# Another order for the tail of a group in an eight-phase attention kernel

## The chip, the cores and the metric

The kernel runs on one core of one Trainium2 chip. Time is device time in microseconds. Before the change three runs took 2131.72, 2135.64 and 2136.29 us, so the median is 2135.64 us.

TensorE does the matrix products and the transposes, VectorE and ScalarE drain PSUM and do the elementwise work, GpSimd does elementwise work on SBUF, and SyncE issues the loads. Each engine works through its own list of instructions in order and waits on semaphores that the others raise.

## The reference

Four small transformer layers run one after the other on x of shape (16, 128, 256), with a context of shape (16, 128, 192). All is float32. The heart of three of them is attention with 16 heads of 64:

```python
def _attn(x, ctx, Wq, Wk, Wv, Wo, bo):
    q = (x @ Wq).reshape(b, n, HEADS, DHEAD)
    k = (ctx @ Wk).reshape(b, m, HEADS, DHEAD)
    v = (ctx @ Wv).reshape(b, m, HEADS, DHEAD)
    sim = jnp.einsum('bihd,bjhd->bhij', q, k) * scale
    attn = jax.nn.softmax(sim, axis=-1)
    out = jnp.einsum('bhij,bjhd->bihd', attn, v).reshape(b, n, INNER)
    return out @ Wo + bo
h = _ln(x, g1, be1)
x = _attn(h, h, Wq1, Wk1, Wv1, Wo1, bo1) + x        # self attention
h = _ln(x, g2, be2)
x = _attn(h, context, Wq2, Wk2, Wv2, Wo2, bo2) + x  # cross attention
h = _ln(x, g3, be3)
y = h @ Wp + bp
x = a * jax.nn.gelu(gate, approximate=False) @ W2 + b2 + x
```

Layer 1 is a cross attention with 8 heads of 256 and a norm behind it, and layer 2 is one cross attention with a norm ahead of it.

## The kernel before

The layers are cut into eight **phases** (`KIND`): self, cross, feed-forward, l1, cross, self, cross, feed-forward, numbered 0 to 7. x stays in SBUF. Each phase goes over the 16 batches in 8 **groups** of two (g0 to g7); g1 to g5 are one loop body, g0, g6 and g7 are written out. The five attention phases are 0, 1, 4, 5 and 6, and only their body `attention` is changed, on ScalarE, VectorE and TensorE. GpSimd's body stays as it is.

A group has 16 heads for each of two batches. Its scores fill eight PSUM banks' worth, the **quads** 0 to 7 (one bank `psS[i % 4]` each). For a quad VectorE takes the negated row maxima (L947), ScalarE makes four exponentials with their sums, each followed by a read of its accumulator (L610), VectorE makes the reciprocals of the sums (`reciprocals`, L956), GpSimd multiplies the quad by them (`normalise`, L510, tile `Pr`), and TensorE transposes the result (L1317, `turn_probabilities`). VectorE copies that out (L961), and TensorE weighs the values with it (L1401).

Work is shifted against itself. While a group is computed, TensorE also projects the q, k and v of the group after it, in 12 **pieces** in the two banks `psG` (L1279 to L1281, three products of high and low parts for each product), and makes its first four quads of scores. Quads 0 to 3 of the next group are therefore exponentiated in the **tail** of this group, and their `normalise` and transposes are the first things of the next group: transpose 0, transpose 1, piece 0, transpose 2, piece 1, transpose 3.

The tail also prepares the group after the next: TensorE transposes its normed x, one batch at a time (**X0**, **X1**, L1291, from `Z`), and in a cross phase its context (**C0**, **C1**, L1299, from `cRaw`). ScalarE rounds what was transposed to a high part (L583 for x, L594 for context), and VectorE makes the low part (L912 and L915 for x, L927 for context). Each of these uses one of the two `psG` banks in turn, which comes free with VectorE's low part. The last piece of the tail is the **merge** with the output weights, one for each batch (**M0**, **M1**): 24 products of 128x256 into `psO[b]`, after which VectorE adds the residual (L972, tile `X`).

`tail_order` writes the order of all these by hand, and the three engines follow it. The wait that decides when a bank is free is `bank_free`: piece 0 of the next group waits until all uses of bank 0 by this group, C0 among them, are drained.

In g6 (`left == 1`) the tail also rounds two chunks of the next phase's weights on ScalarE (`round_chunk`, L572, or L569 and L570 for a chunk that is stacked), and VectorE makes their low parts (`low_chunk`, L1212, tiles `WAl`, `WAh`).

Of the kernel before, what the change touches and what calls it, by code (L numbers as in the profile page):

```python
# [139 lines left out]
def tail_order(nxt):  # L140

    if not nxt:
        return ["M0", "M1"]
    return ["X0", "M0", "X1", "C0", "M1", "C1"] if KIND[nxt[0]] == CROSS else ["X0", "M0", "X1", "M1"]


def ring_places(order):
# [68 lines left out]
def build(nc, t, out):  # L218
    with ExitStack() as ctx:
# [150 lines left out]
        def wa_due(ph, chunks):  # L370
            return before(A_CHUNKS, ph) + chunks
# [188 lines left out]
        def _(act):  # L560
# [45 lines left out]
            def exps(ph, g, i, scores):  # L606
                qb = quads_before(ph, g)
                act.wait_ge(max_ready, qb + i + 1)
                for h in range(4):
                    ins = act.activation(Pr[:, i % 4, h * P:(h + 1) * P], scores[:, h * P:(h + 1) * P], ACT.Exp,  # L610
                                         bias=negmax[:, i % 4, h:h + 1], accum_out=esum[:, i % 4, h:h + 1])
                ins.then_inc(exp_done, 1)
# [46 lines left out]
            def attention(ph, g, left):  # L659
                ub, proj, nxt = uses_before(ph, g), projected(ph, g, left), prepared(ph, g, left)  # L660
                p0 = 12 if proj else 0
                for u in range(2):
                    if proj:
                        drain_q(proj[0], u, ub + 2 * u)
                        drain_k(u, ub + 2 * u + 1)
                    if opens(g):
                        round_b(ph, u)
                    if left == 0 and attends(ph + 1):
                        if u == 0:
                            act.wait_ge(g_full, uses_before(ph, g))  # L670
                        round_chunk(ph + 1, 4 + u)
                round_o(ph, g, 0)
                round_o(ph, g, 1)
                exps(ph, g, 4, psS[0])
                exps(ph, g, 5, psS[1])
                if proj:
                    drain_q(proj[0], 2, ub + 4)
                exps(ph, g, 6, psS[2])
                exps(ph, g, 7, psS[3])
                if proj:  # L680
                    drain_k(3, ub + 7)
                    drain_v(proj[0], 0, ub + 9)
                if left == 1:
                    act.wait_ge(raw_loaded, raw_due(ph + 1))
                    act.wait_ge(g_full, ub + 8)
                    round_chunk(ph + 1, 0)
                    round_chunk(ph + 1, 1)
                round_o(ph, g, 2)
                round_o(ph, g, 3)
                if proj:  # L690
                    exps(*proj, 0, psS[0])
                    exps(*proj, 1, psS[1])
                    drain_v(proj[0], 1, ub + 11)
                order = tail_order(nxt)
                for use, k in zip(order, ring_places(order)):
                    if use[0] in "XC":
                        turn = turn_x_batch if use[0] == "X" else turn_c_batch
                        turn(nxt[0], int(use[1]), ub + p0 + k, k % 2)
                    if use == "X0":
                        if proj:  # L700
                            exps(*proj, 2, psS[2])
                        if left == 1:
                            round_chunk(ph + 1, 2)
                    if use == "X1":
                        if proj:
                            exps(*proj, 3, psS[3])
                        if left == 1:
                            round_chunk(ph + 1, 3)

            def mlp(ph, g, left):  # L710
                nxt, ub = prepared(ph, g, left), uses_before(ph, g)
# [131 lines left out]
        def _(dve):  # L843
# [110 lines left out]
            def reciprocals(ph, g, i):  # L954
                dve.wait_ge(exp_done, quads_before(ph, g) + i + 1)
                dve.reciprocal(rsum[:, i % 4, :], esum[:, i % 4, :]).then_inc(rsum_ready, 1)  # L956
# [61 lines left out]
            def attention(ph, g, left):  # L1018
                ub, proj, nxt = uses_before(ph, g), projected(ph, g, left), prepared(ph, g, left)
                p0 = 12 if proj else 0  # L1020
                own_writes(ph, g)

                def norms(start, end):
                    if nxt:
                        for n in range(start, end):
                            norm_part(*nxt, n)

                drain_turned(ph, g, 0)
                drain_turned(ph, g, 1)
                norms(0, 3)  # L1030
                drain_turned(ph, g, 2)
                norms(3, 6)
                drain_turned(ph, g, 3)
                norms(6, NORM_PARTS)
                low_o(ph, g, 0)
                low_o(ph, g, 1)
                for i in range(4, 8):
                    score_maxima(ph, g, i)
                reciprocals(ph, g, 4)
                reciprocals(ph, g, 5)  # L1040
                if proj:
                    drain_k(2, ub + 5)
                drain_turned(ph, g, 4)
                reciprocals(ph, g, 6)
                if proj:
                    drain_q(proj[0], 3, ub + 6)
                drain_turned(ph, g, 5)
                reciprocals(ph, g, 7)
                drain_turned(ph, g, 6)
                if proj:  # L1050
                    drain_v(proj[0], 0, ub + 8)
                drain_turned(ph, g, 7)
                low_o(ph, g, 2)
                low_o(ph, g, 3)
                if proj:
                    score_maxima(*proj, 0)
                    score_maxima(*proj, 1)
                    drain_v(proj[0], 1, ub + 10)
                    score_maxima(*proj, 2)
                    score_maxima(*proj, 3)  # L1060
                order = tail_order(nxt)
                for use, k in zip(order, ring_places(order)):
                    b = int(use[1])
                    if use[0] == "M":
                        residual(ph, g, b)
                    else:
                        turn = turn_x_batch if use[0] == "X" else turn_c_batch
                        turn(*nxt, b, ub + p0 + k, k % 2)
                    if use in ("X0", "X1") and proj:
                        for i in range(2):  # L1070
                            reciprocals(*proj, 2 * b + i)
                    if use == "M0" and left == 1:
                        dve.wait_ge(wa_split, wa_due(ph + 1, 2))
                        low_chunk(ph + 1, 2)
                    if use == "M1" and left == 1:
                        low_chunk(ph + 1, 3)

            def mlp(ph, g, left):
                nxt, ub = prepared(ph, g, left), uses_before(ph, g)
# [630 lines left out]
```

## Time and profile before

| what | value |
|---|---|
| median of three runs | 2135.64 us |
| the profiled execution | 2135.43 us |
| its span | 2133.6 us |
| TensorE busy | 2029.3 us, 95% |
| VectorE busy | 1357.8 us, 64% |
| ScalarE busy | 1140.6 us, 53% |
| GpSimd busy | 621.1 us, 29% |
| mean granted TensorE clock | 0.976 |

The busy shares are averages over all phases. A matmul that follows another is issued before the first has ended, so the time that a row of matmuls needs is read from the start of one to the start of the next, not from the durations. The granted clock is 1.0 at 2.4 GHz and 0.5 at 1.2 GHz.

### The profile page before, as it was taken

What the parts mean: (1) busy time and instruction counts of PE and PEld (TensorE: products, weight loads), DVE (VectorE), ACT (ScalarE), POOL (GpSimd) and SP (SyncE); (2) the same over time, 40 slices, a digit from 0 to 9 for tenths busy, and PEclk for the clock granted to TensorE, in tenths of its full rate; (3) what the DMA queues carried; (4) which work ended last, traced back from release to release, by engine and by line L of the source; (5) the groups of instructions that cost most, each with busy time, mean ns of one, the idle gap of its engine ahead of it and who ended that gap; (6) DMA issues with size and microseconds to landing.
All of it is one profiled execution on the core that took longest, in us unless ns stands there. A gap on an engine that the chain in (4) does not pass through costs nothing. (4 is left out here: it accounts for less than half of the span.)

```text
span 2133.6 us, 49248 instructions
## 1 busy us (share of the span) xinstructions
PE 2029.3 (95%) x17632; PEld 1866.4 (87%) x17632; DVE 1357.8 (64%) x3638; ACT 1140.6 (53%) x4102; POOL 621.1 (29%) x577
## 2 busy tenths in 40 slices
PE   6999989999989999999978999989999899998999
PEld 5899988999889977888867999989999889997999
DVE  5666666767656633445366766776666676766665
ACT  4555565565644434535345555655555656565344
POOL 2322242332434400101022322432222432224343
PEclk9999999999989999999998999999999999999999
DMA  4200001000040020000002000011000020000000
GB/s 142 85 0 0 0 6 65 11 5 10 1 130 13 1 79 6 11 10 5 11 6 84 11 10 5 1 40 46 0 0 0 6 70 6 10 5 2 10 16 15
DMA packets 37107, 49.93 MB, mean 23 GB/s; under 512 B 10369, under 2 KB 31873, under 8 KB 35713
## 3 DMA queue, kind: packets, MB, share of 16 engines
q1 hardware_dynamic: 36562, 47.20, 7.0%
q8 instruction: 72, 1.18, 0.2%
q10 hardware_dynamic: 432, 1.21, 0.1%
q14 instruction: 41, 0.34, 0.1%
HBM read 46.31 MB, written 2.10 MB: 23 GB/s over the span
## 5 line engine op out<-in xcount | busy, mean ns | idle before, releaser
L510 POOL TENSOR_TENSOR Pr<-Pr,rsum 128x512 f32<-128x512 f32 x352 | 371.4, 1064 | 1239.1 <-DVE rsum L956 1239.0
L610 ACT ACTIVATE Pr<-psS,negmax 128x128 f32<-128x128 f32 x1408 | 499.3, 397 | 143.4 <-DVE negmax L947 143.3
L1279 PE MATMUL psG<-hTh,WAh 128*128 128x256 f32 x1088 | 334.3, 307 | 10.7 <-DVE hTl L915 4.1
L610 ACT ACTIVATION_READ_ACCUMULATOR Pr<-psS,negmax 128x1 f32 x1408 | 334.6, 238 | 0.0
L1280 PE MATMUL psG<-hTl,WAh 128*128 128x256 f32 x1088 | 314.1, 289 | 0.0
L1281 PE MATMUL psG<-hTh,WAl 128*128 128x256 f32 x1088 | 314.1, 289 | 0.0
L1317 PE MATMUL psS<-ident,Pr 128*128 128x128 f32 x1408 | 220.5, 286 | 48.3 <-POOL Pr L510 48.2
L1279 PE MATMUL psO<-WBh,Oh 128*128 128x256 f32 x896 | 261.3, 292 | 0.6 <-DVE Ol L965 0.6
L1281 PE MATMUL psO<-WBh,Ol 128*128 128x256 f32 x896 | 253.6, 283 | 0.0
L1280 PE MATMUL psO<-WBl,Oh 128*128 128x256 f32 x896 | 253.5, 283 | 0.0
L961 DVE COPY big<-psS 128x512 f32<-128x512 f32 x320 | 216.2, 686 | 52.1 <-PE psS L1317 49.8
L947 DVE TENSOR_REDUCE negmax<-psS 128x4 f32<-128x512 f32 x352 | 223.2, 681 | 28.9 <-PE psS L1501 26.4
L1317 PEld LDWEIGHTS psS<-ident,Pr 128*128 128x128 f32 x1408 | 167.0, 145 | 75.5 <-POOL Pr L510 61.5
L1279 PEld LDWEIGHTS psG<-hTh,WAh 128*128 128x128 f32 x1088 | 214.7, 197 | 19.4 <-issue 4.6
L1280 PEld LDWEIGHTS psG<-hTl,WAh 128*128 128x128 f32 x1088 | 215.2, 198 | 0.0
L1281 PEld LDWEIGHTS psG<-hTh,WAl 128*128 128x128 f32 x1088 | 214.4, 197 | 0.0
L965 DVE TENSOR_TENSOR Ol<-psO,Oh 128x512 fp32r<-128x512 f32 x160 | 109.4, 690 | 142.8 <-ACT Oh L617 142.8
L1279 PEld LDWEIGHTS psO<-WBh,Oh 128*128 128x128 f32 x896 | 171.6, 192 | 1.2 <-issue 1.0
L1280 PEld LDWEIGHTS psO<-WBl,Oh 128*128 128x128 f32 x896 | 172.0, 192 | 0.0
L1281 PEld LDWEIGHTS psO<-WBh,Ol 128*128 128x128 f32 x896 | 171.6, 192 | 0.0
L1401 PE MATMUL psO<-big 128*64 128x128 f32 x2560 | 163.8, 282 | 5.5 <-DVE big L961 5.5
L1366 PE MATMUL psS<-big 64*128 64x128 f32 x2560 | 166.9, 281 | 0.0
(171 smaller groups left out, 4572.1 us busy)
## 6 DMA issues: line engine op xcount, KB each, us to landing
cRaw<-in_ctx SPq DMA_DIRECT2D x32, 192.0 KB, 2.4
raw<-in_L_xattn_Wq SPq DMA_DIRECT2D x3, 1024.0 KB, 5.0
raw<-in_L_xattn_Wo SPq DMA_DIRECT2D x3, 1024.0 KB, 11.6
raw<-in_L_xattn_a_Wq SPq DMA_DIRECT2D x2, 1024.0 KB, 5.4
raw<-in_L_xattn_a_Wo SPq DMA_DIRECT2D x2, 1024.0 KB, 14.1
cRaw<-in_ctx SPq DMA_DIRECT2D x32, 64.0 KB, 2.2
raw<-in_L_xattn_ff_Wp SPq DMA_DIRECT2D x1, 2048.0 KB, 8.2
raw<-in_L_xattn_Wq SPq DMA_DIRECT2D x1, 2048.0 KB, 7.3
```

The source lines that it names most:

```text
L510: pool.tensor_tensor(p4, p4, rsum[:, i % 4, :].unsqueeze(2).to_broadcast([P, 4, P]), ALU.mult).then_inc(p_ready, 1)
L610: ins = act.activation(Pr[:, i % 4, h * P:(h + 1) * P], scores[:, h * P:(h + 1) * P], ACT.Exp, bias=negmax[:, i % 4, h:h + 1], accum_out=e ...
L947: dve.reduce_max(negmax[:, i % 4, :], scores, AX_X, negate=True).then_inc(max_ready, 1)
L961: dve.tensor_copy(PA[:, i % 4, :], psS[i % 4][:, :]).then_inc(pt_ready, 1)
L965: dve.tensor_tensor(o_parts(Ol, o), psO[o % 2][:, :].rearrange("p (b n) -> p b n", b=2), o_parts(Oh, o).bitcast(F32), ALU.subtract).then_i ...
L1279: pe.matmul(ps, lh, rh, start=start, stop=False)
L1280: pe.matmul(ps, lh, rl, start=False, stop=False)
L1281: return pe.matmul(ps, ll, rh, start=False, stop=stop)
L1317: ins = pe.transpose(ps[:, h * P:(h + 1) * P], Pr[:, i % 4, h * P:(h + 1) * P], ident[:, :])
L1366: ins = pe.matmul(psS[2 * (j % 2) + e][:, at:at + P], Q[rows, 2 * j + p, tok], K[rows, 2 * j + p, tok], start=True, stop=True)
L1401: ins = pe.matmul(psO[j % 2][e * HD:(e + 1) * HD, at:at + P], V[:, b, h * HD:(h + 1) * HD], PA[:, 2 * (j % 2) + e, at:at + P], start=True, ...
```

## The change

Three things are changed, in the tail of an attention group alone. The order of the merges and transposes is another one: where the group to be prepared is a cross group, X0, M0, X1, C0, M1, C1 becomes M0, X0, X1, M1, C0, C1; otherwise X0, M0, X1, M1 becomes M0, X0, X1, M1. On ScalarE the exponentials of quads 2 and 3 come in one block behind X1; before, quad 2 came behind X0 and quad 3 behind X1. On VectorE the reciprocals of quads 0 and 1 still come behind X0 and those of quad 2 behind X1, and those of quad 3 now come behind the residual of M1; in g6 both low parts of weights come behind them.

```diff
@@ tail_order
-    return ["X0", "M0", "X1", "C0", "M1", "C1"] if KIND[nxt[0]] == CROSS else ["X0", "M0", "X1", "M1"]
+    return ["M0", "X0", "X1", "M1", "C0", "C1"] if KIND[nxt[0]] == CROSS else ["M0", "X0", "X1", "M1"]
@@ ScalarE, attention
-                    if use == "X0":
-                        if proj:
-                            exps(*proj, 2, psS[2])
-                        if left == 1:
-                            round_chunk(ph + 1, 2)
-                    if use == "X1":
-                        if proj:
-                            exps(*proj, 3, psS[3])
-                        if left == 1:
-                            round_chunk(ph + 1, 3)
+                    if use == "X1" and proj:
+                        for i in range(2):
+                            exps(*proj, 2 + i, psS[2 + i])
+                            if left == 1:
+                                round_chunk(ph + 1, 2 + i)
@@ VectorE, attention
                     if use in ("X0", "X1") and proj:
-                        for i in range(2):
-                            reciprocals(*proj, 2 * b + i)
-                    if use == "M0" and left == 1:
-                        dve.wait_ge(wa_split, wa_due(ph + 1, 2))
-                        low_chunk(ph + 1, 2)
-                    if use == "M1" and left == 1:
-                        low_chunk(ph + 1, 3)
+                        for i in range(2 * b, b + 2):
+                            reciprocals(*proj, i)
+                    if use == "M1":
+                        if proj:
+                            reciprocals(*proj, 3)
+                        if left == 1:
+                            dve.wait_ge(wa_split, wa_due(ph + 1, 2))
+                            low_chunk(ph + 1, 2)
+                            low_chunk(ph + 1, 3)
```

VectorE at the end of a group whose next but one is a self group, from the last two maxima of the next group's scores on (phase 0, g0). Before:

```order
L947 TENSOR_REDUCE negmax<-psS 128x4 x2
L912 TENSOR_SCALAR hTf<-psG,norm_cols 128x128 x2
L915 TENSOR_TENSOR hTl<-hTf,hTh 128x2x128
L956 RECIPROCAL rsum<-esum 128x4 x2
L972 TENSOR_TENSOR X<-psO,XB 128x256
L912 TENSOR_SCALAR hTf<-psG,norm_cols 128x128 x2
L915 TENSOR_TENSOR hTl<-hTf,hTh 128x2x128
L956 RECIPROCAL rsum<-esum 128x4 x2
L972 TENSOR_TENSOR X<-psO,XB 128x256
```

The same place after the change, where lines below 146 stand 3 to 5 lines earlier in the file (L967 is the residual, L907 and L910 the low part of x, L951 the reciprocals):

```order
L942 TENSOR_REDUCE negmax<-psS 128x4 x2
L967 TENSOR_TENSOR X<-psO,XB 128x256
L907 TENSOR_SCALAR hTf<-psG,norm_cols 128x128 x2
L910 TENSOR_TENSOR hTl<-hTf,hTh 128x2x128
L951 RECIPROCAL rsum<-esum 128x4 x2
L907 TENSOR_SCALAR hTf<-psG,norm_cols 128x128 x2
L910 TENSOR_TENSOR hTl<-hTf,hTh 128x2x128
L951 RECIPROCAL rsum<-esum 128x4
L967 TENSOR_TENSOR X<-psO,XB 128x256
L951 RECIPROCAL rsum<-esum 128x4
```

The residual of M0 now stands ahead of X0's low part and of the reciprocals of quads 0 and 1, and the reciprocals of quad 3 stand behind the residual of M1.

VectorE at the end of g6 of phase 0, whose next but one is a cross group, again from the last two maxima. Before:

```order
L947 TENSOR_REDUCE negmax<-psS 128x4 x2
L912 TENSOR_SCALAR hTf<-psG,norm_cols 128x128 x2
L915 TENSOR_TENSOR hTl<-hTf,hTh 128x2x128
L956 RECIPROCAL rsum<-esum 128x4 x2
L972 TENSOR_TENSOR X<-psO,XB 128x256
L1212 TENSOR_TENSOR WAl<-raw,WAh 128x1024
L912 TENSOR_SCALAR hTf<-psG,norm_cols 128x128 x2
L915 TENSOR_TENSOR hTl<-hTf,hTh 128x2x128
L956 RECIPROCAL rsum<-esum 128x4 x2
L927 TENSOR_TENSOR cTl<-psG,cTh 128x2x128
L972 TENSOR_TENSOR X<-psO,XB 128x256
L1212 TENSOR_TENSOR WAh<-raw,WAl 128x1024
```

And after (L1209 is the low part of a chunk of weights, L922 that of the context):

```order
L942 TENSOR_REDUCE negmax<-psS 128x4 x2
L967 TENSOR_TENSOR X<-psO,XB 128x256
L907 TENSOR_SCALAR hTf<-psG,norm_cols 128x128 x2
L910 TENSOR_TENSOR hTl<-hTf,hTh 128x2x128
L951 RECIPROCAL rsum<-esum 128x4 x2
L907 TENSOR_SCALAR hTf<-psG,norm_cols 128x128 x2
L910 TENSOR_TENSOR hTl<-hTf,hTh 128x2x128
L951 RECIPROCAL rsum<-esum 128x4
L967 TENSOR_TENSOR X<-psO,XB 128x256
L951 RECIPROCAL rsum<-esum 128x4
L1209 TENSOR_TENSOR WAl<-raw,WAh 128x1024
L1209 TENSOR_TENSOR WAh<-raw,WAl 128x1024
```

The low part of C0 stood ahead of M1's residual and of the second low part of weights; now both parts of the context come behind both chunks, as the next row of the list.

## Rows read from the trace of the kernel before

**Rows 1.** Page, part 1: busy us, share and instructions of each engine.
```profile
PE 2029.3 (95%) x17632; PEld 1866.4 (87%) x17632; DVE 1357.8 (64%) x3638; ACT 1140.6 (53%) x4102; POOL 621.1 (29%) x577
```
**Rows 2.** Waits of TensorE, longest in total: us, times, longest us.
```profile
PE psS L1317 <- POOL Pr L510: 48.2, 43, 4.7
```
**Rows 3.** Timeline, TensorE, tail of phase 0's g3: start, us, line, [idle before].
```profile
183.82 0.38 PE L1291 MATMUL psG<-ident,Z 128*128 128x128 f32 x2
183.95 0.36 PE L1279 MATMUL psO<-WBh,Oh 128*128 128x256 f32 x1
...
186.90 0.38 PE L1291 MATMUL psG<-ident,Z 128*128 128x128 f32 x2
...
190.00 1.04 PE L1317 MATMUL psS<-ident,Pr 128*128 128x128 f32 x8
190.79 0.36 PE L1279 MATMUL psG<-hTh,WAh 128*128 128x256 f32 x1
```
**Rows 4.** Timeline, the other engines in the same tail.
```profile
185.42 0.73 DVE L912 TENSOR_SCALAR hTf<-psG,norm_cols 128x128 f32<-128x128 f32 x2 [0.90 <-ACT hTh L583]
...
186.18 0.42 DVE L915 TENSOR_TENSOR hTl<-hTf,hTh 128x256 fp32r<-128x256 f32 x1
...
186.77 2.04 POOL L510 TENSOR_TENSOR Pr<-Pr,rsum 128x512 f32<-128x512 f32 x2 [12.66 <-DVE rsum L956]
...
187.32 0.81 ACT L583 ACTIVATE hTh<-psG,norm_cols 128x128 fp32r<-128x128 f32 x2 [0.61 <-PE psG L1291]
...
188.02 0.37 ACT L610 ACTIVATE Pr<-psS,negmax 128x128 f32<-128x128 f32 x1
...
188.16 0.73 DVE L912 TENSOR_SCALAR hTf<-psG,norm_cols 128x128 f32<-128x128 f32 x2 [0.52 <-ACT hTh L583]
```
**Rows 5.** Timeline, tail of a cross group (phase 4, g2), all engines.
```profile
1236.52 0.38 PE L1291 MATMUL psG<-ident,Z 128*128 128x128 f32 x2
...
1240.72 0.37 ACT L610 ACTIVATE Pr<-psS,negmax 128x128 f32<-128x128 f32 x1
...
1242.08 0.41 ACT L594 ACTIVATE cTh<-psG 128x256 fp32r<-128x256 f32 x1
...
1242.53 0.42 DVE L927 TENSOR_TENSOR cTl<-psG,cTh 128x256 fp32r<-128x256 f32 x1
...
1243.92 0.36 PE L1279 MATMUL psG<-hTh,WAh 128*128 128x256 f32 x1
```
**Rows 6.** Timeline, tail of phase 0's g6, all engines.
```profile
289.27 0.38 PE L1291 MATMUL psG<-ident,Z 128*128 128x128 f32 x2
...
290.75 0.86 ACT L583 ACTIVATE hTh<-psG,norm_cols 128x128 fp32r<-128x128 f32 x2
...
293.08 3.11 POOL L510 TENSOR_TENSOR Pr<-Pr,rsum 128x512 f32<-128x512 f32 x2 [4.13 <-DVE rsum L956]
...
294.06 1.23 DVE L1212 TENSOR_TENSOR WAl<-raw,WAh 128x1024 fp32r<-128x1024 f32 x1 [0.69 <-ACT WAh L572]
...
296.93 1.06 ACT L570 ACTIVATE WAl<-raw 64x1024 fp32r<-64x1024 f32 x1
...
298.02 0.66 ACT L594 ACTIVATE cTh<-psG 128x256 fp32r<-128x256 f32 x2
...
299.08 0.36 PE L1279 MATMUL psG<-hTh,WAh 128*128 128x256 f32 x1 [1.24 <-DVE cTl L927]
```
**Rows 7.** Timeline, TensorE's longest wait of phase 0's g7.
```profile
315.86 1.12 PE L1317 MATMUL psS<-ident,Pr 128*128 128x128 f32 x4 [3.71 <-POOL Pr L510]
```
**Rows 8.** Two stretches: us, busy (x) by engine, PEclk, DMA share, GB/s.
```profile
296.00:300.00 4.00, 2.57 (x21) 2.16 (x21) 2.11 (x6) 2.64 (x5) 2.88 (x4) 1.00 0.05 10
315.00:322.00 7.00, 6.14 (x29) 6.14 (x30) 3.05 (x7) 4.02 (x22) 3.60 (x4) 0.51 0.01 2
```
**Rows 9.** Timeline, phase 4's g6 tail and the start of g7.
```profile
1372.24 0.40 PE L1291 MATMUL psG<-ident,Z 128*128 128x128 f32 x2
...
1380.48 1.73 DVE L1212 TENSOR_TENSOR WAl<-raw,WAh 128x1024 fp32r<-128x1024 f32 x1
...
1382.27 0.39 PE L1279 MATMUL psG<-hTh,WAh 128*128 128x256 f32 x1
```

## The prediction, made before the changed kernel ran

> **What bounds the kernel now.** I read the shares first [rows 1]: TensorE is busy for 95% of the span, the next engine for 64%. Then its waits [rows 2]: the longest kind, for GpSimd's normalised quads, costs 48.2 us in all over 43 places, most of it at the start and end of phases. Then the timeline of a steady tail [rows 3]: X0 starts at 183.82, M0 0.13 later, X1 at 186.90, the transposes of the next group's quads at 190.00 and piece 0 at 190.79, and no row has idle time before it. So in a steady group TensorE sets the pace, and the others have slack. A change of order can take nothing from TensorE's work; it can only remove waits, of which the tail has none, or use up the slack of a chain that feeds TensorE. The reader should look for the slack that is smallest: GpSimd has normalised quads 0 and 1 by 186.77 + 2.04 = 188.81 [rows 4], and transpose 1, the second half of the row at 190.00, starts 0.79 / 2 = 0.40 later, at 190.40. The slack is 1.6 us.
>
> **TensorE's own work.** The same 48 products of the merges and the same transposes are issued. M0 alone takes 186.90 - 183.95 = 2.95 from its start to X1 [rows 3], of which about 0.08 is the slower first product behind a transpose; I take 2.87 for a merge right behind piece 11. X0 and X1 now stand side by side and save one such switch, and pairs of transposes side by side issue a little slower. I book 0 for both, with +-0.1 us a group.
>
> **The chain of quads 0 and 1.** VectorE makes their reciprocals behind X0's low part, and X0 now stands behind M0. Worked out from the start of the tail: M0 2.87; from the transpose to ScalarE 187.32 - 186.90 = 0.42; ScalarE's two roundings 0.81; to VectorE about 0.05 (188.16 against 187.32 + 0.81); from VectorE's first multiply of X0 over its low part and the reciprocals to GpSimd 186.77 - 185.42 = 1.35; two quads 2.04; and 0.05 of my own for the hand-over [rows 3, 4]. The sum is 7.59. Transpose 1 then starts at 183.82 + 7.59 = 191.41, and not at 190.40: TensorE waits 1.0 us, in two bits, ahead of transposes 0 and 1. Behind transpose 1 nothing on TensorE can go first, since it works in order; so piece 0 and all of the group shift by 1.0.
>
> **Company on SBUF.** GpSimd's two quads now run while VectorE makes X1's low part (L915, 0.42 us, both inputs in SBUF). Before, they hardly met. The nearest row is in phase 0's g6 [rows 6]: beside VectorE's 1.23 us subtraction of weights, two quads took 3.11 instead of 2.04, so 1.07 more. By that ratio L915 costs 0.37; from the same rows the low bound is 0. I take 0.3, which makes a self tail 1.3.
>
> The Trainium skill (GPSIMD Engine Reference, Key points) has a rule that speaks against the change here: GpSimd shares its SBUF interfaces with VectorE, and they contend with VectorE instructions that have two SBUF inputs. The rows of L1212 agree; by the rule the whole 0.42 of L915 would be lost, and the sum below would be 1.6 us more.
>
> **Cross tails.** There the first transposes wait in the same way, but piece 0 also needs C0 drained from bank 0, and C0 is now turned last. ScalarE: X0 at 2.87 + 0.42 = 3.29 from the start of the tail, X1 and the exponentials of quad 2 each 188.02 - 187.32 = 0.70 on, at 3.99 and 4.69; a quad takes 1242.08 - 1240.72 = 1.36, so C0 starts 2 x 1.36 later, at 7.41, for 0.41; then VectorE's low part for 0.42, with allowances of 0.1 ahead of it and 0.1 ahead of the product [rows 4, 5]. That is 8.44. Piece 0 started 1243.92 - 1236.52 = 7.40 from the start of the tail [rows 5], so it comes 1.04 us later. The chain of quads 0 and 1 ends at 7.59 + 0.3 + 0.40 = 8.29, inside that. The unbroken block of exponentials is what stands in front of C0.
>
> **g6 of phases 0 and 5.** Rounding two chunks stands in ScalarE's block too, and VectorE's low parts of both chunks stand ahead of C0's. From X0 (290.75) to the context (298.02) ScalarE worked without a gap; the same instructions now start at 289.27 + 3.29 = 292.56, 1.81 later. The second chunk is then rounded at 296.93 + 1.06 + 1.81 = 299.80, VectorE's low part of it takes 1.2, C0's low part 0.42, and with 0.1 for the hand-over piece 0 starts at about 301.5 against 299.08: +2.5 [rows 6]. TensorE is then idle for some 4 us at a stretch. After a wait of 3.71 [rows 7] the granted clock was 0.51 over seven us, and after one of 1.24 it stayed 1.00 [rows 6, 8]. So these two also lose clock: at most about half of the 6.14 busy us, 3; I take 2.3, and 4.8 for each tail.
>
> **g6 of the others.** In phase 4, piece 1 starts as soon as the low part of chunk 3 is made (1380.48 + 1.73, then 1382.27) [rows 9]. Both low parts now stand back to back behind quad 3's exponentials, which end some 8.5 us into the tail (3.29, twice 0.70, two quads of about 1.4 and a rounding of about 1.0 between them; an estimate), at 1380.8. They take 1.2 and 1.2 to 1.7: piece 1 at 1383.4 to 1383.9, so I take +1.4. In phases 1 and 6 no pieces follow and both low parts stand ahead of VectorE's copies; I put 0.8 on each, with 0 and 1.5 as bounds.
>
> **The sum.** Attention tails with a projected next group: 8, 7, 8, 8 and 7, so 38. 13 are steady self ones (six in phase 0, six in 5, g7 of 4): 13 x 1.3 = 17. 20 are steady cross ones (six each in 1, 4 and 6, g7 of 0 and 5): 20 x 1.04 = 21. Then 2 x 4.8 = 9.6, 1.4 and 1.6. Together 16.9 + 20.8 + 9.6 + 1.4 + 1.6 = +50 us on the profiled execution's 2135.43, which lies 0.2 from the median: **2186 us**, 2.4% slower. What the later quads do is covered: the product of quad 3 is ready about 3 us before its transpose, which stands behind pieces 0 and 1.
>
> **Rivals.** *(A) Slower by less.* The bank is not what holds piece 0 and L915 costs GpSimd nothing. Then every steady tail costs 1.0 or, in cross tails, 7.59 + 0.40 - 7.40 = 0.6: 13 + 12, and seams of 8 without loss of clock: 2168. For it: GpSimd's rows are rough, and the two met for 0.1 us without loss. Against it: the wait of 1.24 at 299.08 names just this bank [rows 6].
>
> *(B) VectorE falls behind.* GpSimd starts its first pair of quads 183.82 + 5.50 - 186.77 = 2.55 later than before. The bias addition that it does behind the quads (L522) then meets VectorE's small norm steps of the next group. TensorE's own shift pays 1.0 to 1.3 of that and the gap between GpSimd's pairs some more; if the rest, some 0.8, holds VectorE up beyond its slack, the second half of a cross group waits too: 20 x 0.8 more, 2202. Against it: VectorE is busy for 64% only [rows 1].
>
> *(C) The clock falls after each new wait.* 33 times 2.3 is 76 more: 2262. The wait of 1.24 with the clock at 1.00 [rows 8] speaks against it, with waits shorter and split here.
>
> *(D) Not slower.* TensorE gains where M0 needs nothing and goes first, and where the context is turned without a merge in between: the wait ahead of piece 0 in g6 of phases 0 and 5 goes, 2 x 1.24 = 2.5 less [rows 6], 2133. It decides only if the chain from X0's transpose to GpSimd's second quad takes less than the 190.40 - 186.69 = 3.7 that are left behind M0; it takes 7.59 - 2.87 = 4.7, and each link is a row.
>
> *(E) The change does not do what it says*, the reciprocals of quads 0 and 1 being still ahead of M0's residual: excluded by the list of VectorE's instructions.
>
> **How the numbers follow.** Forecast 65%, its own range 2176 to 2196; A 14%, B 12%, C 4%, D 3%, others 2%. The range of 8 in 10 reaches into A and to B: 2166 to 2203. Less than 0.2% (4 us) cannot be told from no change; faster is D and its like at 2%, same 2%, slower 96%.
>
> **What would show it.** Right: from one steady group's first transposes to the next's it takes 1.3 us more in self groups and 1.0 more in cross groups; TensorE waits for GpSimd's quads in both of the first transposes, some 0.4 and 0.9 us, and in cross groups for VectorE's `cTl` ahead of piece 0; GpSimd's two quads take over 2.04; the seams of phases 0 and 5 show a wait near 4 us and a clock near 0.5 behind it. Wrong: no idle rows ahead of the first transposes, or new waits in the middle of the group (B), or a granted clock under 1 in steady groups (C).

## The result, and the profile after

The changed kernel takes **2174.45 us** (median of 5 runs, 2174.09 to 2179.34) against 2135.64 us (5 runs, 2131.20 to 2136.39): the ratio is 1.020, with a 95% interval of 1.0189 to 1.0211, and the difference 38.8 us. The forecast was 2186, with 2176 to 2196 as its own range and 2166 to 2203 as the wider one: the measured time lies 1.5 us below the first and inside the second. The profiled execution of the changed kernel is the longest of its five, 2179.34 us. Of the 43.9 us between the two traces 2.9 belong to the opening ahead of the first group, where TensorE waits 9.0 us for the first `hTl` instead of 4.1; the kernels below, whose opening is the same work, lie between the two. I leave it out; 41 us remain.

The page, part 1, in the form of [rows 1], then TensorE's longest kinds of waits, in the form of [rows 2] (us, times, longest):

```profile
PE 2046.3 (94%) x17632; PEld 1864.6 (86%) x17632; DVE 1367.5 (63%) x3638; ACT 1140.9 (52%) x4102; POOL 626.3 (29%) x577
```
```profile
PE psS L1314 <- POOL Pr L510: 54.2, 73, 4.7
PE psG L1276 <- DVE hTl L910: 11.0, 2, 9.0
PE psG L1296 <- DVE hTl L910: 9.5, 24, 1.8
...
PE psG L1276 <- DVE cTl L922: 8.5, 4, 3.8
```

As many instructions as before. The waits for GpSimd's quads have risen from 43 to 73, yet by only 6 us. The third row is a kind that no step of the prediction had: the transposes of the context (L1296) wait for the low part of x.

The self tail that answers to [rows 3, 4], all engines. M0 starts 2.87 us ahead of the first row, at 191.08.

```profile
193.95 0.60 PE L1288 MATMUL psG<-ident,Z 128*128 128x128 f32 x4
...
194.37 1.51 ACT L583 ACTIVATE hTh<-psG,norm_cols 128x128 fp32r<-128x128 f32 x4 [2.49 <-PE psG L1288]
...
196.05 0.42 DVE L910 TENSOR_TENSOR hTl<-hTf,hTh 128x256 fp32r<-128x256 f32 x1
...
196.39 0.23 DVE L951 RECIPROCAL rsum<-esum 128x4 f32<-128x4 f32 x2
...
196.64 4.22 POOL L510 TENSOR_TENSOR Pr<-Pr,rsum 128x512 f32<-128x512 f32 x4 [15.26 <-DVE rsum L951]
...
197.28 0.68 DVE L910 TENSOR_TENSOR hTl<-hTf,hTh 128x256 fp32r<-128x256 f32 x1
...
197.73 0.66 PE L1314 MATMUL psS<-ident,Pr 128*128 128x128 f32 x4 [0.31 <-POOL Pr L510]
...
198.91 0.65 PE L1314 MATMUL psS<-ident,Pr 128*128 128x128 f32 x4 [0.52 <-POOL Pr L510]
...
199.32 0.36 PE L1276 MATMUL psG<-hTh,WAh 128*128 128x256 f32 x1
```

Follow it as a relay: TensorE at 193.95, ScalarE 0.42 later, VectorE to 196.64, GpSimd, and TensorE again, waiting twice. Piece 0 starts 199.32 - 191.08 = 8.24 us into the tail, where it was 190.79 - 183.82 = 6.97 [rows 3]. That is 1.27 later.

The cross tail that answers to [rows 5]. Its M0 starts at 1258.55.

```profile
1264.03 4.22 POOL L510 TENSOR_TENSOR Pr<-Pr,rsum 128x512 f32<-128x512 f32 x4 [14.02 <-DVE rsum L951]
...
1265.41 0.44 PE L1296 MATMUL psG<-ident,cRaw 128*128 128x128 f32 x2 [0.29 <-DVE hTl L910]
...
1265.87 1.09 PE L1314 MATMUL psS<-ident,Pr 128*128 128x128 f32 x8
...
1265.97 0.72 ACT L594 ACTIVATE cTh<-psG 128x256 fp32r<-128x256 f32 x2
...
1266.45 0.76 DVE L922 TENSOR_TENSOR cTl<-psG,cTh 128x256 fp32r<-128x256 f32 x2
...
1266.93 0.39 PE L1276 MATMUL psG<-hTh,WAh 128*128 128x256 f32 x1
```

Piece 0 starts 8.38 us into the tail instead of 7.40 [rows 5], 0.98 later. The transposes of quads 0 and 1 stand in one row with no idle time before it: here it is C1 that waits, for bank 1. The first low part of the context ends at about 1266.45 + 0.42 = 1266.87, and piece 0 starts 0.06 later. That wait is hidden behind the transposes' end and shows as no idle time, though the prediction had an idle row there.

From one group's first transposes to the next's, a steady self group went from 35.13 us to 36.40 (36.34 in phase 5) and a steady cross group from 33.9 to between 34.7 and 35.25, in the middle of phases 4 and 6 to 34.91.

The seam of phase 0's g6, which answers to [rows 6, 7, 8]: timeline, then two stretches (columns as there).

```profile
312.71 0.55 PE L1276 MATMUL psG<-hTh,WAh 128*128 128x256 f32 x1 [3.85 <-DVE cTl L922]
...
328.56 0.55 PE L1314 MATMUL psS<-ident,Pr 128*128 128x128 f32 x3 [1.53 <-POOL Pr L510]
```
```profile
312.00:316.00 4.00, 3.29 (x17) 3.33 (x18) 3.36 (x13) 0.36 (x1) 1.36 (x1) 0.57 0.25 66
328.00:335.00 7.00, 6.44 (x47) 5.96 (x48) 4.66 (x10) 4.34 (x22) 3.63 (x4) 1.00 0.01 2
```

The wait ahead of piece 0 is there (3.85) with the clock down behind it (0.57). But the wait in g7, which was 3.71 with seven us at 0.51 behind it [rows 7, 8], is now 1.53 with the clock at 1.00. The g7 of phase 5 has the same two waits, but its low clock lasts longer: 0.57 over the eight us from 1711, and not over four.

The seam of phase 1's g6, which has no answer in the rows of before: timeline, then a stretch.

```profile
600.45 3.19 DVE L1209 TENSOR_TENSOR WAl<-raw,WAh 128x1024 fp32r<-128x1024 f32 x2
...
602.61 1.11 PE L1314 MATMUL psS<-ident,Pr 128*128 128x128 f32 x4 [1.34 <-POOL Pr L510]
...
604.89 1.33 PE L1398 MATMUL psO<-big 128*64 128x128 f32 x10 [1.17 <-DVE big L956]
```
```profile
602.00:608.00 6.00, 4.22 (x34) 3.82 (x36) 4.46 (x6) 0.60 (x1) 2.76 (x2) 0.52 0.00 0
```

Both low parts of weights in one piece of 3.19 us keep VectorE's copies, and so TensorE's products with the values, until 604.89.

By phases, the 41 us, each phase from its g0's first transposes to the next phase's, beside what the steps of the prediction add up to (6 x 1.3 + 4.8 + 1.04 for phases 0 and 5, 6 x 1.04 + 0.8 for 1 and 6, 6 x 1.04 + 1.4 + 1.3 for 4):

| phase | forecast | measured |
|---|---|---|
| 0 (self) | 13.6 | 7.8 |
| 1 (cross), with the feed-forward behind it | 7.0 | 9.9 |
| l1 | 0 | -0.8 |
| 4 (cross) | 8.9 | 8.6 |
| 5 (self) | 13.6 | 8.0 |
| 6 (cross), with the feed-forward behind it | 7.0 | 7.6 |

Each trace is one execution, and how long the clock stays low behind the same wait differs from one execution to the next. That alone moves a g7 or a g0 by 1.2 to 1.5 us (5, 7 and 9 show it), and so a row of this table.

### The profile page after: what moved, and what is told of

Same layout as the page of the kernel before. It is cut to its first block and busy times, and to the rows that moved or that the text cites. A ratio compares the mean times of both kernels' runs of the same rounds, so it can differ in the third digit from the quotient of the medians.

```text
span 2177.5 us, 49248 instructions
## 1 busy us (share of the span) xinstructions
PE 2046.3 (94%) x17632; PEld 1864.6 (86%) x17632; DVE 1367.5 (63%) x3638; ACT 1140.9 (52%) x4102; POOL 626.3 (29%) x577
## 5 line engine op out<-in xcount | busy, mean ns | idle before, releaser
L1276 PEld LDWEIGHTS psG<-hTh,WAh 128*128 128x128 f32 x1088 | 213.3, 196 | 36.9 <-issue 13.1
L1314 PEld LDWEIGHTS psS<-ident,Pr 128*128 128x128 f32 x1408 | 162.6, 144 | 93.3 <-POOL Pr L510 75.9
L1398 PEld LDWEIGHTS psO<-big 128*64 128x64 f32 x2560 | 145.0, 142 | 30.0 <-DVE big L956 15.4
```

Of the source, the lines that this page charges most:

```text
L1276: pe.matmul(ps, lh, rh, start=start, stop=False)
L1314: ins = pe.transpose(ps[:, h * P:(h + 1) * P], Pr[:, i % 4, h * P:(h + 1) * P], ident[:, :])
L1398: ins = pe.matmul(psO[j % 2][e * HD:(e + 1) * HD, at:at + P], V[:, b, h * HD:(h + 1) * HD], PA[:, 2 * (j % 2) + e, at:at + P], start=True, ...
```

## The experiments

Where a diff is against the changed kernel or the kernel before, it is said. All ratios are to the kernel before on the same chip, whose median there was 2132.1 to 2133.9 us.

**1. The reciprocals ahead of the merge** (`e_early`, against the changed kernel, VectorE).

```diff
+                if proj:
+                    for i in range(2):
+                        reciprocals(*proj, i)
                 order = tail_order(nxt)
...
-                    if use in ("X0", "X1") and proj:
-                        for i in range(2 * b, b + 2):
-                            reciprocals(*proj, i)
+                    if use == "X1" and proj:
+                        reciprocals(*proj, 2)
```

> The changed kernel, with VectorE's reciprocals of quads 0 and 1 moved ahead of M0's residual. Theory 1 (a self tail loses 1.27 us only because GpSimd gets these reciprocals behind M0 and X0; a cross tail loses 0.98 because the context is drained last): self tails go back to no wait, cross tails still lose about 1.0, so some 13 x 1.27 = 16 us less than the changed kernel, 2158. Rival (the loss comes from the order on TensorE itself, M0 ahead of X0): no change from the changed kernel's 2174.

Measured: 2158.27 us (2155.20 to 2160.21), ratio 1.012 [1.0100, 1.0139]. Steady self groups take 35.13 again. Steady cross groups still take 34.90. Timeline, TensorE, tail of a cross group:

```profile
1252.25 0.60 PE L1290 MATMUL psG<-ident,Z 128*128 128x128 f32 x4
1255.57 0.73 PE L1298 MATMUL psG<-ident,cRaw 128*128 128x128 f32 x4
1256.32 1.09 PE L1316 MATMUL psS<-ident,Pr 128*128 128x128 f32 x8
1257.76 0.39 PE L1278 MATMUL psG<-hTh,WAh 128*128 128x256 f32 x1 [0.35 <-DVE cTl L922]
```

Piece 0 starts at 1257.76 - (1252.25 - 2.87) = 8.38 into the tail, just as in the changed kernel, now with a wait for `cTl`. It is these steady groups that carry the reading. The time is met in part by luck: g7 of phase 4 fell as well, from 44.54 to 39.91, with its wait of 3.09 gone, while phase 6 with what follows it took 2.3 more. So the reciprocals are the whole of the self tail's loss, and in cross tails they cost nothing: there the bank of C0 decides.

**2. The context ahead of the last exponentials as well** (`e_early_context`; against kernel 1, on ScalarE; VectorE's reciprocals of quad 3 and the low parts of weights go behind C1 likewise).

```diff
-                    if use == "X1" and proj:
-                        for i in range(2):
-                            exps(*proj, 2 + i, psS[2 + i])
...
+                    if use == "X1" and proj:
+                        exps(*proj, 2, psS[2])
...
+                    if use == ("C1" if "C1" in order else "X1") and proj:
+                        exps(*proj, 3, psS[3])
```

> As the kernel before this one, and in cross tails both parts of the context are also rounded ahead of quad 3's exponentials on ScalarE, with the reciprocals of quad 3 (and the low parts of weights in g6) behind the context on VectorE. Theory 1: C0 is then drained some 1.3 us earlier, piece 0 comes at about 7.6 us from the start of the tail against 7.4 in the kernel before the change, so 20 x 0.2 = 4 and a few us of seams remain: about 2141. Rival (another wait takes its place in cross tails): stays near 2158.

Measured: 2146.49 us (2143.87 to 2146.61), ratio 1.0064 [1.0047, 1.0082], 5 us above what I expected. Steady cross groups fell to 34.27, not to the 34.1 that I had expected. No wait is left in a steady tail. The rest is TensorE's own. Timeline, TensorE, a cross tail of this kernel, and the same rows of the kernel before:

```profile
1247.80 0.74 PE L1301 MATMUL psG<-ident,cRaw 128*128 128x128 f32 x4
1248.56 1.09 PE L1319 MATMUL psS<-ident,Pr 128*128 128x128 f32 x8
1249.41 0.36 PE L1281 MATMUL psG<-hTh,WAh 128*128 128x256 f32 x1
```
```profile
1239.60 0.38 PE L1291 MATMUL psG<-ident,Z 128*128 128x128 f32 x2
1239.82 0.38 PE L1299 MATMUL psG<-ident,cRaw 128*128 128x128 f32 x2
1239.95 0.36 PE L1279 MATMUL psO<-WBh,Oh 128*128 128x256 f32 x1
...
1242.91 0.38 PE L1299 MATMUL psG<-ident,cRaw 128*128 128x128 f32 x2
1243.13 1.04 PE L1317 MATMUL psS<-ident,Pr 128*128 128x128 f32 x8
```

Four context transposes in a row keep TensorE for 1248.56 - 1247.80 = 0.76 us. Before, C0 took 1239.95 - 1239.82 = 0.13, with M1 behind it, and C1 1243.13 - 1242.91 = 0.22, so 0.35 together. Of the 0.41 between them, M0 right behind piece 11 gives back the 0.08 that the prediction had named, and 0.33 is what the groups are longer by.

**3. The unbroken block alone** (`e_unbroken`, the kernel before with only ScalarE's block unbroken and both low parts of weights behind M1).

```diff
-                    if use == "X0":
-                        if proj:
-                            exps(*proj, 2, psS[2])
...
+                    if use == "X1" and proj:
+                        for i in range(2):
+                            exps(*proj, 2 + i, psS[2 + i])
```

> The kernel before, with its old order of merges and transposes, and only the unbroken block: exponentials of quads 2 and 3 behind X1 on ScalarE (in g6 both low parts of weights behind M1's residual). Theory 1: nothing in self tails, since GpSimd's quads 2 and 3 are covered by piece 0; in cross tails C0 is rounded behind the block, piece 0 at about 7.9 to 8.0 against 7.4: 20 x 0.55 = 11 us, with seams 2147 to 2150. Rival (the block costs nothing): 2136.

Measured: 2150.74 us (2150.26 to 2153.28), ratio 1.0092 [1.0074, 1.0110]. Self groups 35.13, cross groups 34.43 to 34.63, with a wait for `cTl` of 0.23 ahead of piece 0. The time is 0.7 us above the expected range, the groups are as expected: in the old order the block costs only where a context stands behind it.

**4. The new order with the block broken** (`e_broken`, against the changed kernel).

```diff
-                    if use == "X1" and proj:
-                        for i in range(2):
-                            exps(*proj, 2 + i, psS[2 + i])
+                    if use in ("X0", "X1") and proj:
+                        i = int(use[1])
+                        exps(*proj, 2 + i, psS[2 + i])
```

> The changed kernel's order, with the exponentials broken again (quad 2 behind X0, quad 3 behind X1). Theory 1: C0 is rounded at the same moment in cross tails, since the same instructions stand ahead of it, and in self tails the low part of X1 moves away from GpSimd's first pair, so 0 to 3 us less: 2171 to 2175. Rival (the unbroken block is what costs): near 2150 or lower.

Measured: 2189.87 us (2188.09 to 2190.85), ratio 1.0271 [1.0253, 1.0288]. A clear miss, 15 us slower than the changed kernel where I had looked for no loss. Its waits of TensorE, and one place in a cross tail:

```profile
PE psS L1314 <- POOL Pr L510: 54.3, 73, 4.7
PE psG L1296 <- DVE hTl L910: 32.5, 24, 1.9
```
```profile
1232.15 0.44 PE L1296 MATMUL psG<-ident,cRaw 128*128 128x128 f32 x2 [1.29 <-DVE hTl L910]
```

The row that the changed kernel had at 9.5 us in 24 places is now 32.5 in the same 24. With quad 2's exponentials between X0 and X1 on ScalarE, X1 is rounded 1.4 us later, its low part too, and C1, which needs bank 1 back from X1, stands behind it with the transposes of quads 0 and 1. Cross groups take 35.7. Self groups gained the little that I had expected, 36.21 for 36.40. So in the new order the unbroken block is a gain of 0.5 to 0.8 us in a cross group; the old order, with M1 between X1 and C1, has no use for it.

**5. Only the late reciprocals** (`e_late`, the kernel before with the reciprocals of quads 0 and 1 behind X1).

```diff
-                    if use in ("X0", "X1") and proj:
-                        for i in range(2):
-                            reciprocals(*proj, 2 * b + i)
+                    if use == "X1" and proj:
+                        for i in range(4):
+                            reciprocals(*proj, i)
```

> The kernel before, with one thing moved: VectorE's reciprocals of quads 0 and 1 behind X1's low part, beside those of quads 2 and 3. Theory 1 (the start of GpSimd's first pair decides): the pair starts 2.75 us later, at 189.5 in the tail of phase 0's g3, and transpose 1 at about 191.6 against 190.4: self tails lose 1.2, cross tails about 0.8 (first pair from 1242.2, transpose 1 at 1244.3 against 1243.5), together 13 x 1.2 + 20 x 0.8 = 32, about 2168. Rival (GpSimd's quads are covered, and the order on TensorE costs): 2136.

Measured: 2177.92 us (2173.39 to 2178.40), ratio 1.0201 [1.0182, 1.0220], 10 us above. The steady groups came as expected, self 36.37 (+1.24) and cross 34.75 (+0.8), with waits ahead of both first transposes. Timeline, TensorE, a self tail:

```profile
196.32 0.66 PE L1317 MATMUL psS<-ident,Pr 128*128 128x128 f32 x4 [0.46 <-POOL Pr L510]
...
197.32 0.66 PE L1317 MATMUL psS<-ident,Pr 128*128 128x128 f32 x4 [0.34 <-POOL Pr L510]
```

What I missed were the seams: g6 takes 38.01 instead of 36.53 in phases 0 and 5, and 36.84 instead of 33.5 in phases 1, 4 and 6, since there the rounding of a chunk on ScalarE and its low part on VectorE (1.23 us at 303.48 in phase 0) stand between X0 and X1, ahead of the reciprocals' new place. That makes 2 x 1.5 + 3 x 3.3 = 13, and my sum of 13 and 20 tails had left these five out. One late link in 38 tails gives as large a loss as the whole change; that the losses are equal does not make the causes the same, as in the changed kernel's cross tails the context decides (1, 2). And g7 took 40.76 in phase 0 and 39.24 in phase 5, with waits of 3.41 and 3.42: behind the first the clock was 0.57 over four us, around the second it stayed at 1.00.

**6, 7. GpSimd's low parts in g7 cut short** (`e_cut` on the kernel before, `e_cut_after` on the changed one). These two leave out most of the low parts of two chunks of weights, in g7 of phases 0, 4 and 5: GpSimd makes 64 of their 1024 columns.

```diff
                     for c in (4, 5):
-                        low_part(ph + 1, c)
+                        pool.wait_ge(wa_rounded, wa_due(ph + 1, c + 1))
+                        to, off = (WAh, WAl) if stacked(ph + 1, c) else (WAl, WAh)
+                        few = slice(c * CH, c * CH + 64)
+                        pool.tensor_tensor(to[:, few], raw[:, few], off[:, few].bitcast(F32),
+                                           ALU.subtract).then_inc(wa_split, 1)
```

> The kernel before, with GpSimd's two low parts of weights in g7 of phases 0, 4 and 5 cut to their first 64 columns of 1024: most of two chunks' low parts is left out. Theory 2 (in g7 VectorE's norm steps are held for 1.7 to 2.8 us while GpSimd does these; that makes TensorE's waits of 3.71, 3.10 and 3.71 us and the half clock behind them): the waits fall to about 1.5, 0.6 and 1.5 and the clock stays up, so 2 x (2.2 + 2.7) + (2.5 + 2.7) = 15 us less, 2120. Rival (ScalarE's rounding makes the waits): 2134 to 2136.

> The changed kernel with the same two low parts cut to 64 columns. Theory 2: the changed kernel has already lost the hold in phases 0 and 5 (its waits there are 1.53), so only phase 4's g7 gains: 5 us less, about 2169. Rival (the low parts cost in both alike): 15 us less, 2160.

Measured: 2120.20 us (2118.23 to 2121.79), ratio 0.9935 [0.9919, 0.9952], and 2169.38 us (2168.67 to 2170.68), 1.0170 [1.0153, 1.0187]. On the kernel before, g7 of phases 0 and 5 fell from 41.56 to 36.72 and g7 of phase 4 from 42.73 to 36.44. On the changed one those of 0 and 5 did not fall for it: 42.68 and 41.70, where they had been 41.43 and 42.85. The waits are the same (3.84 and 1.52), and the low clock behind the first has changed places: 0.57 over eight us in phase 0, over four in phase 5. Only that of phase 4 fell, from 44.54 to 38.37. So these low parts cost 14 us in the one and 5 in the other. The gap between the two kernels is then 49 us: what the steps had added up to is close to what the new order costs when neither kernel pays for GpSimd's low parts.

**8. The norm first** (`e_zfirst`, against the kernel before, GpSimd in g7).

```diff
                     for c in (4, 5):
+                        if c == 5:
+                            pool.wait_ge(z_ready, 2 * (GROUPS * (ph + 1) + 1) + 2)
                         low_part(ph + 1, c)
```

> The kernel before with one wait more: in g7 of phases 0, 4 and 5 GpSimd waits for the normed x of the group to be prepared (VectorE's last norm step) before its second low part of weights. Theory 2: VectorE's last norm step, which starts 0.03 us behind GpSimd's second low part in phase 0 and is held for 2.8 us, is then not held; GpSimd's part moves by under 1 us and its next quad does not need it. TensorE's waits fall from 3.7 to about 1.5 to 2 in phases 0 and 5, and somewhat in phase 4: 7 to 12 us less than 2136. Rival: GpSimd's later part holds the next quad instead, no change or slower.

Measured: **2119.14 us** (2117.22 to 2120.89), ratio 0.9929 [0.9913, 0.9946]. The time is that of 6, with all of the work done. It beats both kernels, and by more than the 7 to 12 us that I had expected. g7 takes 36.9 in phases 0 and 5 and 38.05 in phase 4 (42.73 before). The timeline of VectorE and GpSimd in phase 0's g7, of the kernel before, of this one, and of the changed kernel:

```profile
308.17 2.38 POOL L497 TENSOR_TENSOR WAh<-raw,WAl 128x1024 fp32r<-128x1024 f32 x1 [1.59 <-ACT WAl L570]
...
308.20 2.82 DVE L894 TENSOR_SCALAR Z<-X,means,rstd 128x256 f32<-128x256 f32 x2
```
```profile
308.08 0.73 DVE L896 TENSOR_SCALAR Z<-X,means,rstd 128x256 f32<-128x256 f32 x2
...
308.89 2.39 POOL L497 TENSOR_TENSOR WAh<-raw,WAl 128x1024 fp32r<-128x1024 f32 x1 [2.43 <-DVE Z L896]
```
```profile
322.29 0.74 DVE L889 TENSOR_SCALAR Z<-X,means,rstd 128x256 f32<-128x256 f32 x2
...
323.05 2.38 POOL L497 TENSOR_TENSOR WAh<-raw,WAl 128x1024 fp32r<-128x1024 f32 x1 [1.59 <-ACT WAl L570]
```

Before, the last step of the norm starts 0.03 us behind GpSimd's subtraction and its two instructions take 2.82 us; in the changed kernel the same step is over just before the subtraction starts, and takes 0.74. Against GpSimd's subtraction it stands 322.29 - 323.05 = -0.76 instead of +0.03, so 0.8 us earlier. GpSimd's first subtraction of the same g7 holds a small step too, here as in both other kernels (1.75 us at 304.84 before, 2.35 at 319.12 in the changed one); without either hold g7 took 36.72 (6), and with the first alone 36.88 here, so that one costs some 0.2 us in phases 0 and 5; in phase 4 it is 1.6 (36.44 and 38.05). The norm itself has time; what is queued behind it on VectorE, as I read it the drains and the row maxima of the scores, has not, and TensorE pays with the wait of 3.71 for a quad [rows 7] and with half a clock behind it [rows 8].

**9. The norm first in the changed kernel** (`e_zfirst_after`, the same two lines).

> The changed kernel, in which GpSimd makes the second of its two low parts of weights in g7 only once the norm of that group's x (tile Z) is done. My theory: in the changed kernel this only matters in phase 4. There GpSimd's second low part starts 0.9 us behind the first and holds one more small step of the norm (2.20 us), and TensorE later waits 3.09 us and runs at half clock. With the gate the g7 of phase 4 should fall from 44.5 us to 38 to 39.5. In phases 0 and 5 the norm is done 0.02 us before the second low part starts anyway, so g7 stays at 41 to 43 there. Sum: 5 to 6.5 us less than the changed kernel, so 2168 to 2170 us. Rival 1: the short g7 of phases 0 and 5 in the changed kernel (41.4 for an expected 45) has another cause than the missed collision; then the gate takes some us from these too, 2160 or below. Rival 2: the gate only moves the second low part, which then delays GpSimd's quads as much as it helped; 2174.

Measured: 2171.53 us (2170.95 to 2173.12), ratio 1.0180 [1.0163, 1.0197]. By groups it went as my theory had it: g7 of phase 4 fell from 44.54 to 39.96 (38 to 39.5 expected), those of phases 0 and 5 stayed (41.43 and 42.85, now 41.69 and 42.88). The time is 1.5 above my upper end; g0 of phase 5 took 1.2 more than in the changed kernel. Both have a wait of 2.69 there; here the clock was 0.66 over the five us from 1457, in the changed kernel 1.00 over the eight from 1466. In the changed kernel only phase 4's second low part still held a step of the norm, a small one, and behind it come a wait and the lower clock. Timeline of the changed kernel there, and a stretch:

```profile
1416.85 2.38 POOL L497 TENSOR_TENSOR WAl<-raw,WAh 128x1024 fp32r<-128x1024 f32 x1 [0.92 <-ACT WAh L572]
...
1417.05 2.20 DVE L866 TENSOR_TENSOR sa<-rstd 128x2 f32<-128x2 f32 x1
```
```profile
1424.00:1432.00 8.00, 6.15 (x30) 6.16 (x31) 3.73 (x9) 5.03 (x27) 3.86 (x4) 0.57 0.00 0
```

So rival 1 of this run falls: the short g7 of phases 0 and 5 has no second cause that the gate would remove.

## Why the prediction was right, and where not

**The chain of quads 0 and 1: right.** GpSimd starts 196.64 - 191.08 = 5.56 into the tail (worked out: 5.50), transpose 1 at 7.83 (7.89 with its company). It is the sole cause in self tails, by 1 and 5.

**Company on SBUF: the loser was named wrongly.** I had GpSimd lose 0.3. GpSimd lost about 0.2 up to its second quad, but VectorE more: its low part beside the quads took 0.68 at 197.28, and 0.42 at 196.05 with GpSimd at rest. The self tail came out at 1.27 for 1.3, since two small errors cancel.

**Cross tails: right in size, right in cause, one wait was missing.** +0.98 for +1.04: the context is rounded 1265.97 - 1258.55 = 7.42 into the tail, for 7.41. That the block stands in front of C0 is shown by 1, 2 and 3: with the reciprocals early, piece 0 waits for `cTl` and starts as late as ever. But I had C1 free to go. It waits for bank 1, which X1 gives back late, and TensorE spends there a part of what it would otherwise spend ahead of piece 0 (9.5 us in 24 places). Experiment 4 shows how near this wait was: up to 0.8 us a group more with the block broken.

**TensorE's own work: off.** I booked 0 with +-0.1. In cross tails the context's transposes side by side cost 0.4 more, of which a merge gives back 0.08, by 2. In the changed kernel piece 0 waits for its bank anyway, so the sum did not feel it.

**g6 of phases 0 and 5, 2 x 4.8: the step that failed.** Its first half was good: piece 0 starts 312.71 - 300.37 = 12.34 into the tail, where it was 299.08 - 289.27 = 9.81, so +2.53 for +2.5, and the clock fell behind the wait, for some 3.4 us in phase 0 and 6.9 in phase 5 (worked out from 0.57 over four and over eight us). What I left out was that the g7 behind it, whose wait of 3.71 stood in my own rows [rows 7], would not stay as it was. I used that row only as evidence on the clock and never asked what had made it. VectorE's step began 0.03 us behind GpSimd's there (8); moving the tail put it 0.8 us earlier, and with it went 2 us of wait and the half clock behind that wait. g6 and g7 of phase 0 together are longer by 0.4 us and those of phase 5 by 1.8, where 4.8 + 1.04 were forecast for each pair: 9.5 us too much, as much as the whole gap between 50 and 41. What these seams cost for themselves stands in the traces of 8 and 9, where neither kernel has the collision there: g6 and g7 of phase 0 take 37.03 + 41.69 against 36.56 + 36.88, so +5.3, and those of phase 5 37.02 + 42.88 against 36.55 + 36.87, so +6.5. The 5.84 forecast lies between, and the shorter and the longer low clock are what tells the two apart. So the step's failure is not in what the new tail costs but in the 4.7 us a place that the kernel before was already losing in g7 (41.56 against 36.88) and that went with the change.

**The other seams.** 1.4 for g6 of phase 4: piece 1 waits 1.56 for `WAl` and starts 1410.19 - 1398.29 = 11.90 into the tail instead of 1382.27 - 1372.24 = 10.03, so 1.9 later, since the two low parts take 3.19 us and not 2.4 to 2.9; its g7 was longer by 1.8, as the collision is there in both kernels. For phases 1 and 6 I had 0.8 each, with 1.5 as the upper bound, and this is outside: g6 is longer by 1.1 and 1.0 and what follows it by 2.1 each. I had both low parts ahead of the copies and priced the delay of the copies alone. They run beside GpSimd's quads (3.19 us for two), the waits at 602.61 and 604.89 follow each other, and in phase 1 the clock is at half for 6.8 us behind them, where it was for 3.4. This and the collision pull in opposite directions: 4.6 us too little here, 9.5 too much there. Some 2.5 us more of the gap between 50 and 41 lie in g0 of phases 5 and 6, where behind waits of 2.4 to 2.9 us the clock fell in the trace before and not in the one after (group times 38.99 to 39.17 and 38.23 to 37.90, where 1.3 and 1.04 more were forecast); that is a difference between two executions, and nothing shows that the change made it. That the time came out within 12 us of the forecast is in part luck, as these errors have opposite signs.

**The rivals.** A: L915's cost to GpSimd was small, but the bank did hold piece 0, so its mechanism falls, though its time of 2168 was nearer than mine (6 us off, mine 12). B: no new waits in the middle of a group. C: the granted clock stays up in steady groups. D and E fall by the time and by the list.

The Trainium skill (SBUF — State Buffer, Who interferes with whom) has the shared port pair of VectorE and GpSimd as an exclusive lock. A VectorE `tensor_scalar` in a two-port mode contends for it, and so does an operation with two inputs in SBUF beside a GpSimd instruction that reads SBUF; in the two-port case whoever issues first has the pair for the whole instruction, and the other is blocked. The rows agree that VectorE is held to the end: GpSimd's instruction ends at 308.17 + 2.38 = 310.55, and the pair of steps that VectorE issued at 308.20 is over only at 311.02. The low part of 0.68 at 197.28 fits too: the quad that GpSimd had begun at 196.64 took a quarter of 4.22 us, to 197.70, and the low part issued at 197.28 ended at 197.96. Either engine can be the one that is held: beside VectorE's 1.23 us subtraction it was GpSimd that lost 1.07 [rows 6]. The prediction carried that ratio over to a place where GpSimd was already at work, which is why it had the loser wrong. That the first to start always wins is not shown: at 1430.42 the norm step starts 0.05 us ahead of GpSimd by the recorded times and is held all the same (rows in the last section).

## What to carry to other kernels

A change of order costs where the smallest slack of a feeding chain is, and that slack can be read as the time from the start of the tail link by link: here an estimated 7.89 us of chain against 190.40 - 183.82 = 6.58 us of cover gave 1.3 for the measured 1.27 of a steady self group. Of every long wait of the kernel before, also of those far behind the change, ask what made it, before leaving it as it is in the sum: one that hangs on two engines meeting can come or go with a shift of under 1 us, and is worth mending by itself (here 14 us for one wait). An edit can be a loss in one order and a gain in the other, so the pieces of a change are tried in both.

## What the runs showed that I had not expected

- VectorE's norm step of 128x256 takes 0.41 us as a rule and 2.50 to 2.55 when GpSimd's subtraction of 2.35 to 2.38 us begins at about the same time, 0.03 us before it by the recorded start (308.17, 308.20) or 0.05 behind it (1430.47, 1430.42). In the kernel before, times with min, median and max in ns and first and last start, then the timeline of the second place:

```profile
L894 DVE TENSOR_SCALAR Z<-X,means,rstd x112: 396/410/2553, 7.3 to 2105.8; 128x256 f32 x70, 128x256 f32<-128x256 f32 x42
```
```profile
1430.42 2.88 DVE L894 TENSOR_SCALAR Z<-X,means,rstd 128x256 f32<-128x256 f32 x2
...
1430.47 2.35 POOL L503 TENSOR_TENSOR WBl<-raw,WBh 128x1024 fp32r<-128x1024 f32 x1 [0.89 <-ACT WBh L629]
```

- A copy from PSUM beside the same subtraction was not held, and the small step behind it was. GpSimd and VectorE, phase 0's g7 of the kernel before:

```profile
304.17 2.40 POOL L497 TENSOR_TENSOR WAl<-raw,WAh 128x1024 fp32r<-128x1024 f32 x1 [2.64 <-ACT WAh L572]
...
304.24 0.69 DVE L961 COPY big<-psS 128x512 f32<-128x512 f32 x1
...
304.84 1.75 DVE L871 TENSOR_TENSOR sa<-rstd 128x2 f32<-128x2 f32 x1
```

- Four context transposes in a row keep TensorE for 0.76 us, two for 0.22 ahead of the quads' transposes and 0.13 ahead of a merge.
- TensorE's granted clock fell to half behind waits of 3.09, 3.71 and 3.85 us, for some 3.4 to 6.9 us, and also at 602, after a stretch in which several waits, the longest of 1.34 us, lay close together. It stayed at 1.00 behind a single one of 1.53, and behind the 0.31 and 0.52 of each self tail. Between these the length of the wait does not settle it: behind 2.38 us (before, 1438.15) the clock was 0.57 over four us, behind 2.69 it fell in one kernel and not in another (9), and behind one of 3.42 it stayed at 1.00 where its twin of 3.41 was followed by the drop (5).
